# A recurrence's input products in five slots instead of one, in a fused attention and recurrence layer

**Trace summary.** The page is one execution under the profiler, slowest core; times in us unless marked ns, Lnnn a source line. Parts: engine busy times, 40 slices in busy tenths (PEclk is TensorE's granted clock), DMA queues, the critical chain, the costliest instruction groups (busy, mean ns, idle before and its releaser), DMA issues.

```text
span 668.7 us, 24885 instructions; the slowest of 8 cores (663.9 to 668.7 us)
## 1 busy us (share of the span) xinstructions
PE 554.6 (83%) x10325; PEld 463.3 (69%) x10325; DVE 514.8 (77%) x1534; ACT 438.0 (65%) x1087; POOL 367.7 (55%) x418
## 2 busy tenths in 40 slices
PE   0687456798889888889888898888888999999993
PEld 0465134677777677767777776777777898888883
DVE  3689687788888888888888888888865676666664
ACT  2598266778877878787888778787884333333331
POOL 2388356778877886887788778867884000000000
PEclk9999667999999999999999999999997999999997
DMA  7900000000000000000000000000000121111111
GB/s 161 207 3 1 0 1 1 2 3 2 2 2 3 2 3 3 2 2 2 2 3 2 2 3 3 2 3 2 3 3 2 39 54 26 27 27 27 27 26 26
DMA packets 12805, 11.96 MB, mean 18 GB/s; under 512 B 2705, under 2 KB 12690, under 8 KB 12690
## 3 DMA queue, kind: packets, MB, share of 16 engines
q1 hardware_dynamic: 12258, 10.33, 6.9%
q10 hardware_dynamic: 432, 0.02, 0.0%
HBM read 6.15 MB, written 4.19 MB: 15 GB/s over the span
## 4 chain that ended last, share of the span: by engine, by line
PE 47%; ACT 27%; DVE 14%; issue 7%; POOL 1%; DVEq 0%; ACTq 0%; POOLq 0%
PE bank L1051 13%; PE bank L1030 11%; ACT probs L808 8%; ACT probs_hi L806 7%; PE bank L972 6%; PE bank L957 6%; ACT t_ig L833 4%; PE bank L983 3%; DVE chunk_max L512 3%; ACT t_c L842 2%; DVE two_c L614 2%; DVE h_hi L624 2%; DVE i_g L611 2%; PE bank L1070 2%; PE bank L922 2%
## 5 line engine op out<-in xcount | busy, mean ns | idle before, releaser
L349 POOL TENSOR_TENSOR probs_lo<-probs,probs_hi 128x512 f16<-128x512 f32 x256 | 292.0, 1166 | 60.6 <-ACT probs L808 60.3
L512 DVE TENSOR_REDUCE chunk_max<-bank 128x1 f32<-128x512 f32 x256 | 175.2, 684 | 30.8 <-PE bank L957 28.0
L806 ACT ACTIVATE probs_hi<-bank 128x512 f16<-128x512 f32 x256 | 161.8, 632 | 13.7 <-PE bank L972 12.8
L808 ACT ACTIVATE probs<-bank 128x512 f32<-128x512 f32 x256 | 163.9, 640 | 0.0
L972 PE MATMUL bank<-queries,keys 128*128 128x128 f16 x1024 | 103.0, 225 | 35.3 <-ACT probs L808 33.3
L1030 PE MATMUL bank<-l_hi,U_lo 128*128 128x128 f16 x672 | 131.9, 220 | 0.0
L1030 PE MATMUL bank<-l_hi,U_hi 128*128 128x128 f16 x672 | 130.6, 220 | 0.0
L1030 PE MATMUL bank<-l_lo,U_hi 128*128 128x128 f16 x672 | 130.6, 220 | 0.0
L957 PE MATMUL bank<-keys,queries 128*128 128x512 f16 x256 | 101.6, 397 | 18.4 <-DVE chunk_max L512 17.8
L983 PE MATMUL bank<-vals,probs_hi 128*128 128x66 f16 x1024 | 94.7, 193 | 13.7 <-POOL probs_lo L349 13.1
L972 PEld LDWEIGHTS bank<-queries,keys 128*128 128x128 f16 x1024 | 66.5, 100 | 55.8 <-ACT probs L808 52.9
(11 more groups left out here) (186 smaller groups left out, 1323.1 us busy)
## 6 DMA issues: line engine op xcount, KB each, us to landing
x_all<-in_x_dram SPq DMA_DIRECT2D x16, 256.0 KB, 8.8
out_dram<-y_out SPq DMA_DIRECT2D x64, 64.0 KB, 2.1
V_raw<-in_L_ffn_V_i_dram SPq DMA_DIRECT2D x1, 256.0 KB, 8.9
U_raw<-in_L_ffn_U_i_dram SPq DMA_DIRECT2D x1, 256.0 KB, 8.5
V_raw<-in_L_ffn_V_c_dram SPq DMA_DIRECT2D x1, 256.0 KB, 7.8
U_raw<-in_L_ffn_U_c_dram SPq DMA_DIRECT2D x1, 256.0 KB, 7.6
V_raw<-in_L_ffn_V_o_dram SPq DMA_DIRECT2D x1, 256.0 KB, 7.1
U_raw<-in_L_ffn_U_o_dram SPq DMA_DIRECT2D x1, 256.0 KB, 6.7
```

Of the source, the lines that this page charges most:

```text
L349: pool.tensor_tensor(probs_lo[:, k % PARTS, :], probs[:, k % FULL, :], probs_hi[:, k % PARTS, :], ALU.subtract).then_inc(low_done, 1)
L512: V.tensor_reduce(chunk_max[:, c:c + 1], (peak_ps if u else first_peak_ps)[:, :], AX.X, ALU.max).then_inc(peak_read, 1)
L806: A.activation(probs_hi[:, k % PARTS, :], score_ps[k % 2][:, :], ACT.Exp, bias=LN_SHIFT, scale=score_scale)
L808: A.activation(probs[:, k % FULL, :], score_ps[k % 2][:, :], ACT.Exp, bias=LN_SHIFT, scale=score_scale).then_inc(exp_done, 1)
```

**Old kernel.**

- time, median of 3 runs: 670.13 us (669.75 to 670.73)
- the profiled execution's own time: 670.6 us
- its span, slowest core (all cores): 668.7 us (663.9 to 668.7)
- granted TensorE clock of that core, of full speed: 0.966
- busy: PE / PEld: 554.6 us (83%) / 463.3 us (69%)
- busy: DVE / ACT / POOL: 514.8 (77%) / 438.0 (65%) / 367.7 us (55%)
- chain that ended last, by engine: PE 47%, ACT 27%, DVE 14%, issue 7%, POOL 1%

**Reference program.**

```python
q, k, v = (relu(ln(x) @ W + b) for W, b in ((Wq, bq), (Wk, bk), (Wv, bv)))   # 256 -> 32
x = x + relu(softmax(q @ k.T) @ v @ Wo + bo)
xi, xg, xo = (ln(x) @ U + b for U, b in ((U_i, b_i), (U_c, b_c), (U_o, b_o)))  # 256 -> 256
def step(h, c):                                    # over the 4096 tokens, in order
    i, g, o = sigmoid(xi + h @ V_i), tanh(xg + h @ V_c), sigmoid(xo + h @ V_o)
    c = h * c + i * g
    h = o * tanh(c)
x = x + all h
```

**Patch.** The two halves of the 28 products, both in slot 5, become five pieces in slots 3, 4, 5, 6 and 7 of the same tile, of 6, 6, 6, 5 and 5 products. In each slot they stand where the halves stood: behind the mix, ahead of the work on tokens of stage 2. (A table entry of -5 is slot 3 for tile `t = u - 2`, an entry of -3 is slot 5.)

```diff
-    STEP = {..., 'inputs_o': 3, 'inputs_0': -3, 'inputs_1': -3}
+    STEP = {..., 'inputs_o': 3}
+    GATE_INPUTS = ((-5, 0, 6), (-4, 6, 12), (-3, 12, 18), (-2, 18, 23), (-1, 23, 28))
...
+        def inputs_at(u, c):
+            found = []
+            for slot_of, begin, end in GATE_INPUTS:
+                t, odd = divmod(CHUNKS * (u - LAG) + c - slot_of, CHUNKS)
+                if odd == 0 and 0 <= t < TILES - 2:
+                    found.append((t, range(begin, end)))
+            return found
...
                 if c >= MIX_LAG:
                     mix(u, c - MIX_LAG)
-                for j, part in enumerate(("inputs_0", "inputs_1")):
-                    slot_of, late = STEP[part], j
-                    t, odd = divmod(CHUNKS * (u - LAG) + c - slot_of, CHUNKS)
-                    if odd == 0 and 0 <= t < TILES - 2:
-                        inputs_ig(t, range(j * IG // 2, (j + 1) * IG // 2))
+                for t, which in inputs_at(u, c):
+                    inputs_ig(t, which)
                 tokens(u, c, 2)
```

More of the change, by code:

```diff
@@ L59, in metaformer_layer @@
     WHEN = {'copy_mix': (2, 2), 'turn_mix': (3, 2), 'copy_turned': (4, 0), 'project': (4, 2), 'attended': (4, 1), 'stats': (5, 1), 'roots': (5, 0), 'norm': (7, 0), 'turn_tokens': (8, 0), 'high': (8, 1), 'low': (8, 1), 'turn_max': (6, 1), 'row': (6, 2)}
-    STEP = {'state': 2, 'output': 3, 'gates': 3, 'cell': 3, 'tanh': 4, 'hidden': 5, 'inputs_o': 3, 'inputs_0': -3, 'inputs_1': -3}
+    STEP = {'state': 2, 'output': 3, 'gates': 3, 'cell': 3, 'tanh': 4, 'hidden': 5, 'inputs_o': 3}
+    GATE_INPUTS = ((-5, 0, 6), (-4, 6, 12), (-3, 12, 18), (-2, 18, 23), (-1, 23, 28))
     x_halves = x.rearrange("b h w c -> (b h w) c").rearrange("(g t j) c -> j g t c", j=PER, t=TILES)
```

**Predicted.** The prediction took a ring through several engines, closed once per query tile, to bound the inner loop. Slots 3 and 4 add 20 us, slot 7 about 2 us; 670.1 + 21 gives about 691 us, range 681 to 697.

**After the run.** The kernel now needs 3.4% more time.

The changed kernel takes 693.45 us (692.79 to 694.15), the kernel before, beside it, 670.43 us: a ratio of 1.0342, 95% interval 1.0329 to 1.0355, or 23.0 us more. The page of the kernel after (first its span, then busy time and share of each engine, then the chain that ended last) has as many instructions on each of these engines as the page before, and at most 2% more busy time on any of them.

The account below looks back on a forecast made before the run.

Parts of the forecast that it names:

- The bound was read as a ring, not an engine: Inner loop: a ring passing through several engines once per query tile bounds it, not any one engine.
- 12 products of 0.056 us on the ring, 0.67 us a tile: TensorE slots 3 and 4: six added products each delay the ring, 0.67 us per tile, 20 us for 30 tiles.
- slot 3's six on the ring through the transposed mix: TensorE slot 3: six added products, placed before the transposed mix, are on the ring; part of the 0.67 us per tile.
- The 1.23 us that slot 5 loses come to nothing: TensorE slot 5: losing 22 of 28 products, 1.23 us, lies behind the projection, where TensorE isn't on the ring.
- The way to a faster kernel that the prediction named: Slot 5's long run holds the ring through the turned maximum; breaking it returns 0.54 us per tile, 16 us; faster: chance 0.06.
- Slot 7's five products, 0.05 to 0.1 us a tile, about 2 us: TensorE slot 7, between last mix and next tile's first scores: 0.28 us added, half showing, less slack; about 2 us total.
- The sum: Whole kernel: 20 us plus about 2 us over 30 tiles, tail untouched; 670.1 + 21 gives about 691 us.

**Why the prediction was right, and where it was off.**

The main cause, shown: products that stand ahead of the output projection in TensorE's order delay the one chain that closes once per tile. That chain is a ring: projection, VectorE's residual and statistics, GpSimd's root, ScalarE's normalisation, the last exponential of the tile and the first of the next, TensorE's scores, slots 2 to 4, and the next projection. Beside ScalarE's part runs a second branch, from GpSimd's root through its subtraction, the last mix on TensorE and the next tile's first scores to the same exponential. With the 12 products of slots 3 and 4 put together in slot 4 ahead of the projection the kernel took 695.98 us, with the same 12 in the same slot behind it 677.05 us. Nothing else differs between those two kernels (the kernel before took 670.18 and 670.02 us beside them), and 18.9 us is most of the 23.0 us that the change cost. The rest is mainly the five products in slot 7.

- **The bound was read as a ring, not an engine: right.** No engine was busy for more than 83% of the span before. The time of a tile, 13.16 us, is the sum of the stretches round the ring, and the change's 13.97 us is the sum of the same stretches with two of them longer, by 0.62 and 0.21 us.
- **12 products of 0.056 us on the ring, 0.67 us a tile: right, a little large.** With only the pieces of slots 3 and 4 moved, a tile grew by 0.64 us and the kernel took 689.98 us. In the changed kernel TensorE's way from the scores in slot 2 to the projection grew by 0.65 us, and VectorE's reading of the projection came 0.62 us later. The other 0.03 us were slack: VectorE started 0.72 us behind the projection's start before, when a maximum kept it busy until 0.06 us ahead, and 0.69 us behind it after. The prediction also put slot 3's six on the ring through the transposed mix. They are on it, but through the projection: with the 12 in slot 4 ahead of the projection ScalarE waited for the transposed mix as long as before the change, 1.19 us, and a tile took 13.98 us all the same.
- **The 1.23 us that slot 5 loses come to nothing: right.** With the run in slot 5 cut from 28 to 18 products, the other ten in slots 6 and 7 and none ahead of the projection, the kernel took 676.88 us, against 670.02 us for the kernel before. ScalarE's wait for the turned maximum went from 0.54 us to none, and its wait for GpSimd right behind it from 0.69 to 1.19 us. The way to a faster kernel that the prediction named, 16 us back through that wait, fails on this.
- **Slot 7's five products, 0.05 to 0.1 us a tile, about 2 us: the step that missed.** It was mis-sized by a factor of two to four. The prediction took half of their 0.28 us and then slack off that. The exponential behind the scores started 0.20 us later against the gates' tanh ahead of it (0.47 us behind its start, not 0.27), so only 0.08 us was slack. With pieces in slots 5, 6 and 7 alone a tile grew by 0.18 us, and with the five put behind the next tile's first scores it shrank from 13.97 to 13.77 us, and the time from 693.45 to 689.58 us. TensorE idles 0.33 us for GpSimd ahead of the mix, in both kernels, but the five products stand behind the mix, so this idle time takes up none of them.
- **The sum.** 21 us forecast, 23.0 us measured; the forecast's own terms, 20 us and about 2, make 22, and that the total came so close is luck in part, since the two terms missed in opposite ways. A tile in the middle of the loop gained 0.82 us. Over 29 tiles, from the second copy of the transposed mix to the last but one, the loop went from 381.6 to 404.7 us, which is the 23.0 us. So 30 tiles of 0.82, 24.6 us, would be a little too much: the loop's first tiles are longer in both kernels, and one of them, of 14.01 us before, grew by only 0.16 us. The very first, 14.19 and 15.44 us on these cores, isn't in the sum; it differs by more than 1 us from core to core in either kernel.

The price of a product came from a row: 14 in a row in 0.78 us, 0.056 us each, each with its own weights. The Trainium skill, page "TensorE: Matmul & The Clock Gate", section "Back-to-back issue gap", states about 81 ns for a matmul of 128 columns in a sustained stream with a weight load for each, and a gap of N / 2.4 + 2.5 ns, about 56 ns, for the isolated case. The trace agrees with the second figure and differs from the first, in a stream with a weight load for each; the measurement decides, and by 81 ns the 12 products would have made an estimated 0.97 us a tile, not the 0.64 us measured.

The chain of waits of the kernel before would have misled here. These of its rows (start, us, what) put slot 5's 1.57 us of products on the path and step over 0.43 us of "issue" to the last exponential:

```profile
331.85 1.57 PE bank L1030 x28
...
334.95 0.43 issue
335.38 0.60 ACT probs_hi L806
```

ScalarE's own timeline shows the exponential 0.62 us behind the start of the normalisation, and 0.69 us of idle time ahead of the normalisation, for GpSimd. The Trainium skill, "Perfetto Trace Analysis", section "Optimization Strategy", tells to find the gaps on the engine that one is optimising for, and the instruction that ends each of them. The trace agrees that gaps lead to the cause, here on an engine that was busy for only 65% of the span: with the 12 products behind the projection this gap is 1.25 us and with them ahead 1.83 us, 0.58 us more of the 0.59 us that a tile grew.

A price for each piece, and not for each product, is out: one piece of 12 ahead of the projection made the same tile, 13.98 us, as two of six, 13.97 us, and one of six made it 0.30 us longer than before where 12 in two pieces made it 0.64. A delay of the recurrence by slot 6's piece doesn't show: with the 12 ahead of the projection a tile took 13.79 us with the other 16 all in slot 5, and 13.77 us with six there, five in slot 6 and five in slot 7 behind the scores.

What stays open: with 12 products behind the projection a tile is 0.06 us longer than with none in slots 3 and 4, and nothing here shows why. With slot 7's five put behind the scores the loop gave back 5.4 us in the traced executions and the medians 3.9; the runs lie 4.3 us apart, and where the rest went isn't shown.

**What to carry to other kernels.**

Work moved to another place of an in-order engine is priced by what stands behind it there, not by how evenly it then lies: find the instructions of that engine on which another engine's chain hangs, and put what has time to spare behind them. Twelve products cost 18.9 us more ahead of the projection than behind it, in the same slot. A wait that disappears is only a gain if the next wait on that engine doesn't grow by as much, so read the waits of an engine in order, down to the one that is ended by the ring.
